# Moving four residual additions and the row and column sums from VectorE to TensorE and ScalarE, with new places for the side steps

**Trace summary.** How to read it: one execution, slowest core, us unless ns; L and a number is a source line. 1 busy time by engine, 2 the same in 40 slices (tenths; PEclk the granted TensorE clock), 3 DMA queues, 4 the chain that set the end, 5 groups by cost and what they waited for, 6 DMA issues and landing times.

```text
span 15168.0 us, 190881 instructions
## 1 busy us (share of the span) xinstructions
PE 12942.3 (85%) x60700; PEld 8148.5 (54%) x60700; DVE 13545.8 (89%) x9901; ACT 9178.0 (61%) x10559; POOL 13633.9 (90%) x4234
## 2 busy tenths in 40 slices
PE   7888888888888888888888888888888888888886
PEld 4555555555555555555555555555555555555554
DVE  6988998889898898988899888999989899898996
ACT  4655665656666665665566665665656666566663
POOL 6998999989999898998989998999989899898996
PEclk8998998889899888989889998889988889888997
DMA  4655555555555555555555555555555555555653
GB/s 173 231 214 209 210 217 218 216 206 211 211 220 218 209 213 207 222 219 210 209 210 216 220 212 211 211 212 219 220 205 214 207 219 219 211 211 205 222 221 131
DMA packets 582385, 3200.85 MB, mean 211 GB/s; under 512 B 65875, under 2 KB 65883, under 8 KB 319075
## 3 DMA queue, kind: packets, MB, share of 16 engines
q1 hardware_dynamic: 581346, 3187.69, 56.6%
HBM read 3107.73 MB, written 29.36 MB: 207 GB/s over the span
## 4 chain that ended last, share of the span: by engine, by line
POOL 27%; issue 25%; PE 24%; DVE 17%; ACT 5%; DMA 1%; DVEq 1%; POOLq 0%; ACTq 0%; SPq 0%
POOL ring L884 18%; PE work L1387 13%; POOL ring L867 9%; DVE ring L1375 9%; PE y_acc L1402 6%; DVE slot L1364 4%; PE slot L1387 2%; PE y_acc L1387 2%; ACT ring L1041 1%; ACT L900 1%; DMA b_rows<-cb_rows_scratch 1%; DVE du L1163 1%; ACT stack L940 1%; ACT stack L936 0%; ACT yz L966 0%
## 5 line engine op out<-in xcount | busy, mean ns | idle before, releaser
L884 POOL TENSOR_TENSOR ring<-ring,c_rows 128x2048 f32<-128x2048 f32 x2048 | 9282.8, 4536 | 997.8 <-DVE ring L1375 993.7
L1375 DVE TENSOR_TENSOR_SCAN ring<-ring,slot 128x1024 f32<-128x1024 f32 x2304 | 5263.6, 2285 | 261.6 <-ACT ring L1041 38.2
L1402 PEld LDWEIGHTS y_acc<-wk,ring 128*128 128x128 f32 x32768 | 4252.3, 155 | 1880.0 <-issue 1021.7
L1402 PE MATMUL y_acc<-wk,ring 128*128 128x128 f32 x32768 | 4762.4, 297 | 489.7 <-POOL ring L884 406.8
L867 POOL TENSOR_TENSOR ring<-du,b_rows 128x1024 f32<-128x1024 f32 x1792 | 4236.3, 2365 | 286.6 <-PE y_acc L1402 211.0
L1375 DVE TENSOR_TENSOR_SCAN ring<-slot,ring 128x1024 f32<-128x1024 f32 x1792 | 4074.2, 2274 | 192.1 <-POOL ring L867 116.5
L1041 ACT ACTIVATE slot<-dt,a_neg 128x1024 f32<-128x1024 f32 x1792 | 1997.6, 1115 | 2784.0 <-DVE ring L1375 2777.6
L1364 DVE TENSOR_TENSOR slot<-du,slot 128x1024 f32<-128x1024 f32 x2304 | 2797.4, 1214 | 271.0 <-PE slot L1387 179.7
L1041 ACT ACTIVATE ring<-dt,a_neg 128x1024 f32<-128x1024 f32 x2304 | 2600.9, 1138 | 206.5 <-PE y_acc L1402 157.3
L1387 PE MATMUL work<-h_new,fused 128*128 128x512 f32 x4096 | 2160.0, 638 | 101.7 <-ACT dt L952 53.7
L1387 PE MATMUL slot<-stack,sel 96*128 96x512 bf16 x4608 | 1540.7, 419 | 719.4 <-DVE ring L1375 639.0
(11 more groups left out here) (173 smaller groups left out, 10050.2 us busy)
## 6 DMA issues: line engine op xcount, KB each, us to landing
c_rows<-cb_rows_scratch SPq DMA_DIRECT2D x2048, 1024.0 KB, 4.7
b_rows<-cb_rows_scratch SPq DMA_DIRECT2D x1792, 512.0 KB, 5.5
x_next<-in_x SPq DMA_DIRECT2D x32, 512.0 KB, 5.4
x_new<-x_next SPq DMA_DIRECT2D x32, 512.0 KB, 6.7
h_old<-h_new SPq DMA_DIRECT2D x32, 512.0 KB, 2.9
x_old<-x_new SPq DMA_DIRECT2D x32, 512.0 KB, 6.8
out<-x_old SPq DMA_DIRECT2D x32, 512.0 KB, 2.9
cb_rows_scratch<-stack SPq DMA_DIRECT2D x128, 96.0 KB
```

The costliest lines, as they stand in the source:

```text
L884: pool.tensor_tensor(pair, pair, c_rows[:, k % CB_BUFS, :, :], ALU.mult).then_inc(prod_ready, 1)
L1375: dve.tensor_tensor_scan(slot, a, b, 0.0, MUL, ADD).then_inc(scan_done, 1)
L1402: ins = pe.matmul(chunk(out_t, j), chunk(x, j), kc("ident"), is_transpose=True, start=start and j % (BANK // P) == 0, stop=stop, skip_grou ...
```

**Timings so far.**

| | value |
|---|---|
| POOL busy | 13633.9 us (90%) |
| DVE busy | 13545.8 us (89%) |
| PE busy | 12942.3 us (85%) |
| ACT busy | 9178.0 us (61%) |
| POOL idle before its products, ended by a scan of DVE | 993.7 us |
| PE idle before the spreading of B, ended by a scan of DVE | 639.0 us |
| POOL idle before its inputs, ended by PE's sum | 211.0 us |
| Chain that ended last | POOL 27%, issue 25%, PE 24%, DVE 17%, ACT 5% |
| ACT copy of 128x512 from PSUM (`dt`) | 595 ns |
| PE transpose of 128x128 from `yz` into `work` | 286 ns |
| Granted TensorE clock, mean | 0.895 |

**Computes.**

```python
# x: (32, 128, 32, 32) f32, four pre-activation residual layers
x = x + conv3x3(_gn(x)) + bias                       # layer 0
x = x + mamba_layer(_gn(x), ...)                     # layer 1
x = x + coordinate_layer(_gn(x), ...)                # layer 2
x = x + circuit_layer(_gn(x), ...)                   # layer 3

# layer 1: four readings (as is, channels flipped, tokens flipped, both)
h1 = relu(bn1(nin_w @ x))
xs = concat([v0, v1, v2, v3])
dt = softplus(dt_proj(dtr));  A = -exp(A_log)
def step(h, inp):                                    # 16 states, 256 inner channels, 1024 tokens
    dA = exp(dt_t[..., None] * A)
    h = dA * h + (dt_t * u_t)[..., None] * B_t[:, None, :]
    y = einsum('bdn,bn->bd', h, C_t)
    return h, y
out = relu(bn2(nin2_w @ (mean_of_four(y) + h1)))

# layer 2: row and column means feed a gate and two small scans over 32 positions
x_h, x_w = x.mean(3), x.mean(2)
result = x * adjust_w @ concat([sigmoid(a_h) * x_y, sigmoid(a_w) * x_x])

# layer 3: 4 angles per token, a 16-amplitude circuit, 4 expectations
out = post_w @ z + post_b
```

**Patch.** In layers 0 to 3, the addition of a residual half image was one DVE instruction that read the PSUM bank and the old x. It becomes a PE matmul of the old x with the identity, accumulated into the same bank (`keep0` to `keep3`), and an ACT copy out of the bank. For layer 3 the matmuls of `post` open the bank once, not once per 128 columns. The row and column sums of layer 2 were two DVE reductions; they become eight PE transposes of the normed image (`over`), two ACT copies, sixteen small PE matmuls with a 0/1 matrix (`sums`), and the copy with the scale 1/32 that ACT did already. For the images in the middle, `lay` runs once, at a pace of 3.79 and a window of 0.21 in which it chooses the most urgent step, and the time at which each side step is wanted is shifted by half the entry of `SHIFTS`, a table with a number for each side step of six streams. The plans of the first and the last image still come from the 36 paces, with the changed steps.

```diff
@@ -72,7 +72,7 @@
     ("mlp2y", P), ("adjust", 2 * P), ("in2", 2 * 2 * DI), ("taps2", MH * TAPS), ("conv2_b", MH),
     ("xproj2", MH * XP2), ("dt2_b", MH), ("alog2", MH * NST), ("D2", MH), ("out2", MH * P),
     ("gate_b", 2), ("mlp1_b", 2), ("mlp2_b", 2), ("pre", NQ), ("post_b", 1), ("negstack", 96),
-    ("rowmask", CH), ("mask2", NST), ("pick2", 2),
+    ("rowmask", CH), ("mask2", NST), ("pick2", 2), ("means", 4 + SIDE),
 ]
 
 ONCE = [("in", 2 * DI), ("outp", 2 * DI), ("perm1", AMPS), ("perm2", AMPS), ("rep", P), ("sign", P),
@@ -124,7 +124,7 @@
     s = norm("0")
     for c in range(2):
         b = ("conv0", c)
-        s += [step(("conv0", k, c), "P", b) for k in range(9)] + [step(("add0", c), "D", b)]
+        s += [step(("conv0", k, c), "P", b) for k in range(9)] + [step(("keep0", c), "P", b), step(("add0", c), "A", b)]
     s += norm("1")
     for c in range(2):
         b = ("nin", c)
@@ -187,7 +187,7 @@
     steps = [step(("take", "before"), "D")] + turn_y("before", 1, 1)
     for c in range(2):
         b = ("mix", c)
-        steps += [step(("mix", k, c), "P", b) for k in range(5)] + [step(("relu2", c), "A", b), step(("add1", c), "D", b)]
+        steps += [step(("mix", k, c), "P", b) for k in range(5)] + [step(("relu2", c), "A", b), step(("keep1", c), "P", b), step(("add1", c), "A", b)]
     return steps
 
 
@@ -200,7 +200,10 @@
 def back(apart=True):
 
     s = norm("2")
-    s += [step(("rows",), "D"), step(("cols",), "D"), step(("means",), "A")]
+    for c in range(2):
+        b = ("over", c)
+        s += [step(("over", c), "P", b), step(("over_copy", c), "A", b)]
+    s += [step(("sums",), "P", "sums"), step(("means",), "A", "sums")]
     s += [step(("squeeze",), "P", "squeeze"), step(("squeeze_gelu",), "A", "squeeze"),
           step(("gates",), "P", "gates"), step(("gate_h",), "D", "gates"), step(("gate_w",), "D", "gates"),
           step(("gate_tanh",), "A"), step(("gate_sig",), "A")]
@@ -224,7 +227,7 @@
           step(("outer_h",), "D", "mlp2"), step(("outer_w",), "D", "mlp2")]
     for c in range(2):
         b = ("adjust", c)
-        s += [step(("adjust", i, c), "P", b) for i in range(2)] + [step(("times_x", c), "D", b), step(("add2", c), "D", b)]
+        s += [step(("adjust", i, c), "P", b) for i in range(2)] + [step(("times_x", c), "D", b), step(("keep2", c), "P", b), step(("add2", c), "A", b)]
     s += norm("3")
     s += [step((k,), e, "angles") for k, e in (("angles", "P"), ("angle_b", "D"))]
     s += [step(("turns", 1), "D", "angles"), step(("turns", 0), "D", "angles")]
@@ -234,7 +237,7 @@
           step(("probability",), "A", "unitary")]
     for c in range(2):
         b = ("post", c)
-        s += [step(("post", c), "P", b), step(("result", c), "D", b)]
+        s += [step(("post", c), "P", b), step(("keep3", c), "P", b), step(("result", c), "A", b)]
     return s
 
 
@@ -273,7 +276,7 @@
              "silu": .68, "dt_cb_rows": .6, "part": .6, "dt_abs": .7, "dt_relu": .7,
              "dt_exp": 1.1, "dt_ln": 1.1, "dt_add": 1.8, "dt_copy": .6, "dt_u": .7, "turned_y": .6, "h1": .8, "relu2": .8,
              "squeeze_gelu": .4, "silu2": .8, "mlp_gelu": .3, "sine": .6, "decay2": .6, "stats": .7, "norm": 1.25,
-             "add0": .75, "add1": .7, "rows": 1.2, "cols": 1.9, "taps2": 1.7, "tapsum2": 1.05, "dta2": 1.1, "input2": .7,
+             "add0": .75, "keep0": .9, "keep1": .9, "keep2": .9, "keep3": .9, "add1": .7, "over": .5, "over_copy": .6, "sums": 3.5, "taps2": 1.7, "tapsum2": 1.05, "dta2": 1.1, "input2": .7,
              "scan2": 1.25, "prod2": .7, "ysum2": 1.05, "outer_h": 1.25, "outer_w": 1.25, "times_x": .7, "add2": .7,
              "result": .75, "group_rstd": .55, "take": 1.2, "du2": .7, "dterm2": .7, "dadd2": .7, "yz2": .7}
 UNIT_COST = {"b": 1.26, "scan": 2.32, "spread": .5, "sum": .9, "decay": 1.13, "prod": 4.55, "input": 2.38}
@@ -286,6 +289,37 @@
 LOAD_AT, KEEP_H_AT, OUT_AT, KEEP_X_AT, MOVE_AT = 6, 16, 48, 50, 58
 LAG = {"P": 11., "A": 0., "D": 0., "G": 9.5}
 PACES = [3.2 + .05 * i for i in range(36)]
+
+
+PACE, WITHIN = 3.79, 0.21
+SHIFTS = [
...
+]
 
 
 def unit_of(u):
@@ -378,7 +412,7 @@
     return until
 
 
-def lay(streams, kind, pace):
+def lay(streams, kind, pace, soon_within=SOON, shifts=()):
 
 
 
@@ -395,6 +429,9 @@
         by[("take", p)] = p * NST + NST + 4
     by[("turned_y", "this", 1, 0, 1)] = UNITS - 4
     want = deadlines(streams, by, pace)
+    for stream, shift in zip(streams, shifts):
+        for x, more in zip(stream, shift, strict=True):
+            want[x[0]] += .5 * more
     end, free, at = {}, dict(dict.fromkeys("PADG", 0.) if kind == "first" else LAG), dict.fromkeys("PADG", 0)
     banks, kept, table = [0., 0.], [None, None], HOME
     held = [{} for _ in streams]
@@ -427,7 +464,7 @@
             choices = [x for x in choices if x[0] < 1e8]
             if not choices:
                 continue
-            soon = min(x[0] for x in choices) + SOON
+            soon = min(x[0] for x in choices) + soon_within
             choices = [x for x in choices if x[0] <= soon]
             if table != HOME and e == "A":
                 choices = [x for x in choices if x[2] >= 0 and streams[x[2]][heads[x[2]]][0][0] in TABLE
@@ -511,7 +548,7 @@
         if t:
             takes += turn_y("this", f, h)
     streams += [takes]
-    plans = [lay(streams, kind, pace) for pace in PACES]
+    plans = [lay(streams, kind, PACE, WITHIN, SHIFTS)] if kind == "mid" else [lay(streams, kind, pace) for pace in PACES]
     plan, length = min(plans, key=lambda x: x[1])
     if plan is None:
         raise ValueError("the steps do not fit")
@@ -964,10 +1001,17 @@
                     ins = act.activation(yz[:, p // 4, p % 2, :], y_acc[:, :], ACT.Copy)
                 elif k == "turned_y":
                     ins = act.activation(half(yz[:, name[2], name[3], :], name[4]), w, ACT.Copy)
+                elif k in ("add1", "add2"):
+                    ins = act.activation(half(x_old, name[1]), w, ACT.Copy)
+                elif k in ("add0", "result"):
+                    x, bias = (x_next, "conv0_b") if k == "add0" else (x_old, "post_b")
+                    ins = act.activation(half(x, name[1]), w, ACT.Identity, bias=kc(bias))
                 elif k == "relu2":
                     ins = act.activation(w, w, ACT.Relu, bias=bnw[:, 1, 4:5], scale=bnw[:, 1, 2:3])
                 elif k == "means":
-                    ins = act.activation(um, um, ACT.Copy, scale=1.0 / SIDE)
+                    ins = act.activation(um, w[:, 0:64], ACT.Copy, scale=1.0 / SIDE)
+                elif k == "over_copy":
+                    ins = act.activation(half(t1, name[1]), w, ACT.Copy)
                 elif k == "squeeze_gelu":
                     ins = act.activation(g8[:, :], w[0:RANK, 0:64], ACT.Gelu, bias=bnw[0:RANK, 2, 5:6],
                                          scale=bnw[0:RANK, 2, 2:3])
@@ -1155,9 +1199,6 @@
                     ins = dve.tensor_scalar(gn(name)[:, 18:19], gn(name)[:, 17:18], gn(name)[:, 15:16], 1e-5, ADD, ADD)
                 elif k == "group_shift":
                     ins = dve.tensor_scalar(gn(name)[:, 20:21], gn(name)[:, 14:15], -1.0, gn(name)[:, 19:20], MUL, MUL)
-                elif k == "add0":
-                    x = half(x_next, name[1])
-                    ins = dve.scalar_tensor_tensor(out=x, in0=w, scalar=kc("conv0_b"), in1=x, op0=ADD, op1=ADD)
                 elif k == "dt_u":
                     _, d, h, c = name
                     ins = dve.tensor_tensor(half(du[:, h, :], c), w, half(u_conv[:, d % 2, h, :], c), MUL)
@@ -1165,15 +1206,6 @@
                     p = PASSES - 1 if name[1] == "before" else name[1]
                     dve.wait_ge(sum_done, s * UNITS + (0 if name[1] == "before" else (p + 1) * NST))
                     ins = dve.tensor_tensor(yz[:, p // 4, p % 2, :], y_acc[:, :], silu_z[:, p % 2, :], MUL)
-                elif k == "add1":
-                    dve.wait_ge(x_kept, 16 * s)
-                    x = half(x_old, name[1])
-                    ins = dve.tensor_tensor(x, w, x, ADD)
-
-                elif k == "rows":
-                    ins = dve.tensor_reduce(um[:, 0:32], tile2d(t0), AX.X, ADD)
-                elif k == "cols":
-                    ins = dve.tensor_reduce(um[:, 32:64], t0.rearrange("p (a b) -> p b a", b=SIDE), AX.X, ADD)
                 elif k in ("gate_h", "gate_w"):
                     i = k == "gate_w"
                     ins = dve.tensor_scalar(gate_a[:, 32 * i:32 * i + 32], w[:, 32 * i:32 * i + 32],
@@ -1235,10 +1267,6 @@
                                             w[:, 0:32].unsqueeze(2).broadcast_to([P, SIDE, SIDE]), MUL)
                 elif k == "times_x":
                     ins = dve.tensor_tensor(w, half(t0, name[1]), w, MUL)
-                elif k == "add2":
-                    x = half(x_old, name[1])
-                    ins = dve.tensor_tensor(x, w, x, ADD)
-
                 elif k == "angle_b":
```

(21 more changed lines are left out.)

**Forecast.** The prediction took POOL, DVE and PE, all nearly full, to bound the kernel in turn, with DVE's order holding POOL back. It summed 15168 - 141 (DVE relief) - 50 (new places) = 14977, say 14980 us, range 14770 to 15170 us.

**After the run.** Run time went down by 2.9%.

The kernel after the change took 14730.88 us, median of 4 runs (14720.02 to 14742.86), against 15166.6 us before: a ratio of 0.9713, 95% interval 0.9696 to 0.973, so 436 us or 2.9% less.

The account below looks back on a forecast made before the run.

Parts of the forecast that it names:

- DVE's late scans hold POOL back, so work taken off DVE pays: In the middle of the run POOL, fullest at 90%, loses 993.7 us to late scans, so DVE's order holds it back.
- Half of the 282.7 us that DVE spent on the additions and sums comes off: Six groups leave DVE, 282.7 us or 8.8 us per image; half, 141 us, was counted as coming off the time.
- Twelve us of PE per image give part of it back: Matmuls and transposes added on PE, lifting it to about 414 us per image; some of DVE's 8.8 us returns as waits.
- The new places are worth some 50 us: Earlier DVE scans and filled PE waits recover a share of POOL's 993.7 us: 50 us, a guess with wide bounds.
- The way to the other side, 15260 us, by PE's added time: PE's added 378 us falls where its sums hold the ring; a quarter on the path gives 15260 us; slower: chance 0.15.

**Why the prediction was right in its direction and wrong in its steps and size.**

The measured time is 14731 us against a forecast of 14980 us with a range down to 14770 us. The main cause of the 436 us is that the two halves of the change pay in full only together. With the additions and sums moved and the places still chosen the old way, by the best of 36 paces, the kernel took 15241.6 us, 74 us more than before; with the steps left on DVE and a searched table of places 15105.7 us, 62 us less; with both, by two different tables, 14730.9 and 14811.9 us. That the direction came out right is in part luck: the move, from which the prediction drew most of its gain, went the other way without the searched places.

**DVE's late scans hold POOL back, so work taken off DVE pays.** This step failed. POOL does wait 993.7 us for scans before the change, but under those places DVE is itself held up. With the additions and sums cut to a few columns on DVE, so that DVE did 198 us less and nothing was added elsewhere, the kernel took 15150.5 us, 24 us less. The shortened steps kept their waits: before the additions of layer 3 DVE idled for PE's matmuls for 174.0 us in the kernel before and for 205.8 us in this one. The change takes this wait off DVE too, which the prediction did not count. But that is not enough either: with the steps moved and the places chosen the old way, DVE's wait for PE's spreading of B grew from 179.7 to 458.2 us; after the change it is 95.4 us.

A stretch in which the image is held up before the change is that of units 80 to 95. Three pieces of 10 us from it, in the sixteenth image (length, busy time of PE, weight loads, DVE, ACT, POOL, then the granted clock, DMA share and GB/s):

```profile
7424.00:7434.00 10.00, 10.00 (x30) 6.46 (x30) 5.33 (x5) 4.96 (x7) 4.53 (x1) 0.50 0.33 110
7434.00:7444.00 10.00, 10.00 (x62) 8.13 (x61) 5.86 (x5) 5.65 (x6) 6.52 (x2) 0.89 0.45 152
7444.00:7454.00 10.00, 10.00 (x37) 5.26 (x36) 7.03 (x6) 3.38 (x4) 7.22 (x4) 1.00 0.57 182
```

PE is busy without a break for 30 us, ten of them at a granted clock of 0.50, the lower of its two levels (1.2 GHz), while DVE works for 5.3 to 7.0 and POOL for 4.5 to 7.2 us of ten. In the 10 us ahead PE was busy for 7.9 us. The chain that ended last runs over PE alone from 7422.7 to 7452.1 us. In the first ten, PE works on `post` of layer 3 and on operands of layer 1, and DVE's addition waits for it (start, us, engine, line, tiles, idle before):

```profile
7427.11 3.78 PE L1387 MATMUL work<-yz,postw 128*128 128x128 f32 x16
...
7430.93 0.75 DVE L1270 SCALAR_TENSOR_TENSOR x_old<-work,wk,x_old 128x512 f32<-128x512 f32 x1 [4.42 <-PE work L1387]
```

Behind that come the products with `padded`, of which an image has 40 records (two for each product), 36 of them the 3x3 convolution of the next image; 32 of the 40 stand in this stretch.

```profile
L1387 PE MATMUL work<-padded,wk 128*128 128x512 f32 x32 | 15.9, 593 | 0.0
```

In the kernel after, the same stretch holds 8 of these records:

```profile
L1411 PE MATMUL work<-padded,wk 128*128 128x512 f32 x8 | 3.9, 592 | 0.0
```

Most of the others stand in the next stretch (28 records, 4 before), and that one takes 50.8 us, against 51.2 before. The stretch of units 80 to 95 went from 70.9 to 54.1 us, and on average over the middle images from 69.0 to 55.6 us, out of 15.6 us that an image gained. This is read from the traces; the crowd was not undone by itself, and the convolution alone doesn't set the stretch's length: with the steps moved and the places chosen the old way it held 20 of the records and took 69.0 us, and with the steps on DVE and a searched table it held 24 and took 57.6 us. The page "Perfetto Trace Analysis" of the Trainium skill says under "Optimization Strategy" that "the most-contended engine changes over time" in some kernels, and that interleaving the regimes may help. The trace agrees on the first: over the whole span POOL (90%) and DVE (89%) are ahead of PE (85%), but in this stretch PE is at 65.5 of 70.9 us.

**Half of the 282.7 us that DVE spent on the additions and sums comes off.** There is no such half. With places chosen the old way, freeing 198 us was worth 24 us, and loading DVE with 252 us more (with the steps moved) cost 120 us; under the new ones all of it counts: when reductions that feed nothing gave DVE 251.9 us of work again under the new places, the time rose by 253 us, to 14983.4 us. DVE's busy time really fell by 257 us. Since the kernel with this load put back is still 183 us below the one before, the change can be read as 183 us for the new places and the steps' move without DVE's relief, and 253 us for that relief, in this order only.

**Twelve us of PE per image give part of it back.** The sum came out near, 12.7 us per image by the rows, but by luck: the prediction took one of the two records of each identity matmul, so that these cost 8.6 us and not 4.9, and the transposes and small matmuls, which overlap, cost 4.1 us and not 7.1. (Its 378 us for all images are 384 by its own terms.) The consequence was wrong. With most of that work left out under the new places, 291 us of PE by the rows, the kernel took 14700.0 us, 31 us less. PE's busy time for an image didn't rise to 414 us: it was 402.3 us in the sixteenth image before and 405.6 us after. The page "Perfetto Trace Analysis" of the Trainium skill says under "Identifying the Most-Contended Engine" that matmul busy time is not a good measure of how close a kernel is to roofline, because pipelined instructions look smaller in the trace. The overlap is there in this trace: before the change, the 32768 transposes of the ring last 297 ns each by their records and keep PE busy for 4762.4 us, 145 ns each. Busy time also moved with the clock here: with the added work it fell over the whole run from 12942.3 to 12916.3 us, while those transposes fell to 4515.2 us and the mean granted clock rose from 0.895 to 0.92.

**The new places are worth some 50 us.** This term was mis-sized the most: even with all 282.7 us of DVE off, 50 us for the places end at 14835 us, 104 us above what was measured. On the moved steps the change's table is worth 511 us (15241.6 to 14730.9 us), a second table 430 us. On the steps on DVE a table was worth 62 us: it shortened the stretch of units 80 to 95 too, but units 64 to 79 of the same image then took 67.7 us, 59.9 before, with DVE busy for 60.3 of them. A search for those steps that does better isn't ruled out.

**The way to the other side, 15260 us, by PE's added time.** The move with the places chosen the old way did go there, to 15241.6 us, but leaving most of PE's added work out of that kernel made it 15318.7 us, so PE's added time doesn't explain it. Part of the why is the longer chain. It can be seen where nothing overlaps, in the tail, which grew from 141.5 to 158.3 us from the start of the last scan. The normed image of layer 2 reaches its sums in the tail of the kernel after like this (start, us, engine, line, tiles, idle before):

```profile
14619.88 1.24 ACT L959 ACTIVATE yz<-x_old,gn 128x1024 f32<-128x1024 f32 x1 [3.11 <-DVE gn L1201]
...
14621.17 1.12 PE L1426 MATMUL work<-wk,yz 128*128 128x128 f32 x4 [2.91 <-ACT yz L959]
14622.32 0.60 ACT L1014 ACTIVATE yz<-work 128x512 f32<-128x512 f32 x1 [1.21 <-PE work L1426]
...
14624.13 0.60 ACT L1014 ACTIVATE yz<-work 128x512 f32<-128x512 f32 x1 [1.21 <-PE work L1426]
...
14624.78 7.03 PE L1411 MATMUL work<-wk,yz 128*128 128x4 f32 x32 [0.69 <-ACT yz L1014]
14631.85 0.22 ACT L1012 ACTIVATE s<-work 128x64 f32<-128x64 f32 x1 [7.12 <-PE work L1411]
```

From the end of the norm (14621.12) to the end of the scaled sums (14632.07) it takes 11.0 us; before, two reductions and a scaling copy took 3.4 us. The last image and its tail took 29 us more with the move, whichever way the places of the middle images were chosen.

What stays open: why the move with places chosen the old way loses a little in the middle images (1.2 us each) where the freed DVE alone gained 0.7 us each, for its places are not those of before, and no run separates them from the longer chain; how much of the 77 us that less PE work cost there is the clock's; and how much of the 436 us came through the clock, which rose from 0.895 to 0.92. The clock alone does not order the times: at 0.906 the move with places chosen the old way was slower than the kernel before.

**What to carry to other kernels.**

When the order of work on each engine is fixed ahead, read the limit stretch by stretch: an engine at 89% of the span can be idle just where the time is lost, and a wait for it says who came last and not whose load to cut. Before moving work, cut it in place without any replacement and see what that is worth; here that gave 24 us for 198. Such a cut keeps the waits in front of the work, which a move takes off the engine too, so read those as well. And search the order again together with the move: the order decides which engine's time counts, so that neither change need pay by itself.

**What was not expected of the hardware.**

Less PE work went with a slower kernel under one order: with the additions and sums moved and the places chosen the old way, 291 us less of the added matmuls let the time rise by 77 us, and the granted clock fell from 0.906 to 0.892. Under the order of the change the same cut left the clock higher (0.92 to 0.928) and took off 31 us. In the tail an f32 matmul of 512 columns with the identity took 1.12 us in layer 1, at a granted clock of 1.00, and 2.08 us in the first half of layer 2, at 0.50, and the ACT copy behind it 0.60 us, where DVE's addition had taken 0.67 to 0.75 us in one instruction.
